# Emitting all diagonal score tiles ahead of the probability-value products in a causal attention stage

## What was changed

`_emit_score(4J + jj)` is no longer called in the loop over jj. The body that records a score tile becomes a plain loop over all 4J+4 key tiles; the put-off transposes follow it, and the four PVs follow those. (The name `_emit_score` is left as an empty function that is never called.) No operation is added or removed, and tiles and banks stay the same.

```diff
             for J in reversed(range(4)):
                 tmax = 4 * J + 4
                 def _emit_score(i):
+                    pass
+                for i in range(tmax):
                     sbk = (0, 1, 6, 7)[i % 4]
                     pS = pb[sbk]
                     pSk = f"pb{sbk}"
...
                           reads=[f"eS{i}", "dmask"], writes=[f"eS{i}"],
                           tag="diag")
-                for i in range(4 * J):
-                    _emit_score(i)
                 while pending_trmix:
                     pending_trmix.pop(0)()
                 for jj in range(4):
-                    _emit_score(4 * J + jj)
                     jg = 4 * J + jj
                     pA_ = pb[2 + jj % 2]
                     pAk = f"pb{2 + jj % 2}"
```

## What the kernel has to compute

```python
aw = jnp.einsum('bhqd,bhkd->bhqk', q, k)          # s = 2048, hd = 256
aw = jnp.where(causal, aw, jnp.finfo(aw.dtype).min)
p = jax.nn.softmax(aw, axis=-1)
attn = jnp.einsum('bhqk,bhkd->bhqd', p, v)
out = g * A_mem + (1.0 - g) * attn
```

## Where the time went without the edit

| what | us |
|---|---|
| median of 2 timed runs (4987.67 and 5386.19) | 5186.93 |
| time of the profiled execution | 5017.07 |
| span of its slowest core, core 1 | 5015.5 |
| TensorE matmul busy in that span | 3757.4 (75%) |
| VectorE busy | 1224.4 (24%) |
| ScalarE busy | 812.2 (16%) |
| spans of all cores | 4927.5 to 5015.5 |
| mean granted TensorE clock of core 1 | 0.852 |

### Its profile

The page is one execution under the profiler, slowest core; times in us unless marked ns, Lnnn a source line. Parts: engine busy times, 40 slices in busy tenths (PEclk is TensorE's granted clock), DMA queues, the critical chain, the costliest instruction groups (busy, mean ns, idle before and its releaser), DMA issues.

```text
span 5015.5 us, 54990 instructions; the slowest of 8 cores (4927.5 to 5015.5 us)
## 1 busy us (share of the span) xinstructions
PE 3757.4 (75%) x15234; PEld 1885.5 (38%) x15234; DVE 1224.4 (24%) x3325; ACT 812.2 (16%) x1639; POOL 389.4 (8%) x726
## 2 busy tenths in 40 slices
PE   5678777858877778867777488847787877858877
PEld 0223333323334445433333233324335544523333
DVE  0333343123201222122222333034202112222222
ACT  0233320020001111112222210021011111121121
POOL 0110011101100000000000011102100000000000
PEclk9889878967899998887877678968899998978877
DMA  5565522241221221131100412241321122131001
GB/s 144 201 213 163 170 90 80 85 145 46 77 84 60 75 81 39 56 103 51 34 34 18 147 46 77 86 143 50 108 88 54 44 76 80 31 117 43 26 34 51
DMA packets 193571, 420.08 MB, mean 84 GB/s; under 512 B 34306, under 2 KB 84738, under 8 KB 193282
## 3 DMA queue, kind: packets, MB, share of 16 engines
q1 hardware_dynamic: 149218, 282.29, 18.6%
q0 software_dynamic: 44064, 134.27, 7.1%
HBM read 282.23 MB, written 134.22 MB: 83 GB/s over the span
## 4 chain that ended last, share of the span: by engine, by line
PE 64%; DMA 14%; DVE 7%; issue 7%; ACT 6%; SPq 1%; DVEq 0%; ACTq 0%; POOL 0%; POOLq 0%
PE pb L434 43%; PE pb L894 10%; PE pb L387 4%; PE pb L717 3%; DMA cA<-wo_hl 2%; DMA cC<-w2t 1%; ACT cA L871 1%; PE pb L1100 1%; DMA cA<-wk_hl 1%; DMA cA<-wv_hl 1%; DMA cA<-wq_hl 1%; PE pb L1136 1%; DMA cB<-x 1%; DMA cC<-w 1%; DVE cB L1108 1%
## 5 line engine op out<-in xcount | busy, mean ns | idle before, releaser
L434 PE MATMUL pb<-cA 128*128 128x512 bf16 x7104 | 1655.5, 395 | 233.2 <-issue 64.2
L434 PEld LDWEIGHTS pb<-cA 128*128 128x128 bf16 x7104 | 715.5, 101 | 1121.3 <-issue 420.6
L894 PE MATMUL pb<-vhb,cA 128*128 128x257 f32 x2176 | 533.9, 401 | 185.5 <-DVE cA L876 163.9
L894 PEld LDWEIGHTS pb<-vhb,cA 128*128 128x128 f32 x2176 | 422.1, 199 | 316.0 <-issue 255.1
L387 PE MATMUL pb<-cC 128*128 128x512 bf16 x1536 | 373.0, 403 | 98.5 <-DVE cC L377 79.2
L871 ACT ACTIVATE cA<-pb 128x512 f32<-128x512 f32 x320 | 191.1, 597 | 1192.3 <-PE pb L434 1133.4
L434 PE MATMUL pb<-cB,mT 128*128 128x512 bf16 x1536 | 349.4, 392 | 9.0 <-DVE cB L1108 9.0
L717 PE MATMUL pb<-memz_t,cB 128*128 128x257 f32 x512 | 198.7, 547 | 155.4 <-DVE cB L707 145.5
L387 PEld LDWEIGHTS pb<-cC 128*128 128x128 bf16 x1536 | 153.3, 102 | 318.6 <-issue 170.3
L434 PE MATMUL pb<-cC 128*128 128x512 bf16 x960 | 248.2, 415 | 2.3 <-DMA vhb<-v_s 2.3
L1100 PE MATMUL pb<-idn_t,cC 128*128 128x128 f32 x256 | 99.7, 445 | 190.6 <-DVE cC L1091 120.5
(11 more groups left out here) (98 smaller groups left out, 2396.6 us busy)
## 6 DMA issues: line engine op xcount, KB each, us to landing
cC<-w SPq DMA_DIRECT2D x64, 512.0 KB, 5.0
cB<-x SPq DMA_DIRECT2D x64, 512.0 KB, 4.2
cA<-wq_hl SPq DMA_DIRECT2D x80, 256.0 KB, 6.1
cC<-w2t SPq DMA_DIRECT2D x32, 512.0 KB, 3.6
cC<-w2t SPq DMA_DIRECT2D x64, 256.0 KB, 5.1
ln_s<-cB POOLq DMA_DIRECT2D x32, 512.0 KB, 5.1
qT_s<-cB POOLq DMA_DIRECT2D x128, 128.0 KB, 2.1
am_s<-cB POOLq DMA_DIRECT2D x128, 128.0 KB, 2.0
```

Of the source, the lines that this page charges most:

```text
L434: inst = e.matmul(pq[:, 0:n_free], a, bb, start=(i == 0), stop=(i == n - 1))
L894: inst = e.matmul(pA_[:, 0:HD + 1], expS(i * 512 + jj * 128, i * 512 + jj * 128 + 128), vhb[:, i * (HD + 1):(i + 1) * (HD + 1)], start=(i ...
```

## Measured

The kernel now needs 3.4% less time.

The kernel became faster. The ratio of the times after to before is 0.9661, with a 95% interval of 0.962 to 0.9701. (Many executions fall into a slower state in which the four cores of a die run at a lower granted clock; the ratio leaves those out.) Undisturbed, the changed kernel took 4813 to 4851 us; the four lowest of the ten timed executions before took 4987.67, 4991.53, 5005.97 and 5009.55 us. The profiled executions took 5017.07 us before and 4835.5 us after.

A forecast was written before the change was run, and what follows sets the result against it. TensorE sets the pace where the change acts, stalling once per PV. Terms -164, +14 and +5 sum to -145 us; the mean before, 5002 us, less 145 to 155 gives 4852 us, range 4770 to 4935 us.

The forecast's parts named there:

- The waits that go: TensorE's idle ahead of the PVs, released by the mask, both sequences together: claimed to go with all scores first, -164 us.
- The transposes' new wait: Second pair of transposes waits about 1.84 us, not 0.97, as the last diagonal mask precedes their copies on VectorE: +14 us.
- The third PV's wait for its bank in block J = 0: Short PVs in block J = 0: VectorE frees the bank about 1.5 us after the first PV, second takes 0.9: +5 us.
- The rival, a falling clock that gives the gain back: Granted clock falls as TensorE gets denser, matmuls slow, time stays about 5000 us; chance of within 2% was 0.15.

## Review

### Why the prediction was right, and where its steps were wrong

The main cause of the outcome: each of the 128 products of probabilities with V (PVs) stood right behind the last score that it needs, so TensorE stood idle while ScalarE took the exponential and VectorE masked it. The new order took that idle time from 185.5 us to 0.0 in the profiles, and a kernel that only moved each score one place ahead, with scores and PVs still alternating, took 0.968 of the time before, against 0.966 for the change. The gain comes from hiding a latency, not from grouping like work.

The prediction gave 4852 us with 4770 to 4935 us, on a sum of about -145 us; the changed kernel took 4813 to 4851 us, and the attention stages lost 149 us. The forecast of the direction, the mechanism of the gain and the total were right, but that the sum came out so close was luck: two terms were wrong by 47 and 51 us and cancel. The centre of 4852 us also takes off 150 us where the sum gives 145, without a term for the difference.

- **The waits that go, forecast at -164 us, were about -211 us.** The step was mis-sized in two ways. It took only the idle time released by the mask and left out 21.6 us in front of the same PVs that the trace books as "issue"; the group's full idle was 185.5 us. And it took the wait from the modelled end of the last matmul to the next start. Starts are the better measure: a score at 1719.33 us and its PV at 1722.24 us lie 2.91 us apart, while scores that don't wait follow each other every 1.30 us, and a PV that doesn't wait starts 1.30 us after the score ahead of it as well (1563.66 and 1564.96 us in the kernel with each score one place ahead); so a wait costs 1.61 us and not 1.45. Over the stages that shows in 25.7 us less busy time of TensorE, which holds the effects of the clock as well. 128 times 1.6 us is 205 us, near the 211.
- **The transposes' new wait, forecast at +14 us, was +65 us.** The mechanism named was real: the masks now stand ahead of the copies in VectorE's list. With a second pair of store buffers, which leaves that order alone, the idle released by VectorE was 103.4 us against 94.1 us before, so it costs about 9 us, somewhat less than forecast. What the prediction did not see was the rest. The waits in block J = 0 had been cover for four serial stores of the block before. With them gone the copies caught up with those stores: in the changed kernel VectorE waited for them and TensorE for VectorE, and with the second pair of buffers the idle time released by VectorE fell by 53.5 us and the stages took 52 us less. With the new order in block J = 0 alone, the old one elsewhere, the transposes' idle rose by 50.2 us on core 5 and the kernel took 1.0057 of the time before (interval 1.0031 to 1.0083).
- **The third PV's wait for its bank in block J = 0, forecast at +5 us, did not appear.** In this shortest block the third PV reuses the bank of the first, and VectorE was forecast to free it too late. The PVs' idle after the change is 0.0 us. In the place read in the trace the 20 PV matmuls of that block run in 6.4 us, 0.32 us each, at a granted clock of about 0.7, which gives VectorE longer than forecast to free the bank.
- **The rival, a falling clock that gives the gain back, did not decide it.** The granted clock of the stages did go from 0.93 to 0.90, yet TensorE's busy time there fell. With two pairs of store buffers TensorE was denser still and the clock was 0.91 to 0.92. A part may have been taken back: the kernel with each score one place ahead had a clock of 0.92 to 0.93 and a busy time of 1014.8 us on core 5, 10 us less than the changed kernel's 1025.2 us. These are two traces from different executions, so the 10 us are not shown to be the clock's.

### What to carry to other kernels

Where an engine executes its list in order, put independent work between a result and the instruction that needs it. One place of lead was enough here: it put a score of 1.30 us, and for three PVs of four the PV before as well, into a wait that cost about 1.6 us, and moving everything ahead gained no more (0.9683 and 0.9661 of the time before). Before removing stalls, ask which transfers finish under them: here serial stores of a shared buffer were hidden by the stalls of a short block and cost some 50 us of idle time once they were not. Size a wait on TensorE by the distance of two starts less the distance of the same two without it, not by the idle time behind a modelled end, and count what the trace books as "issue" in front of the same instruction.

### What the runs showed of the hardware

In the places read, the granted clock is low right after the transposes, whether PVs or scores stand there. These are the windows view's rows of after on core 5: scores, transposes, the first 5 us of the PVs, the next 5 us; and then the end of the head, with the long waits, and the scores behind it. The last row is that of the kernel with each score one place ahead, where scores follow the transposes.

```profile
1563.00:1578.00 15.00, 15.00 (x71) 6.89 (x70) 1.49 (x5) 6.57 (x11) 0.00 (x0) 1.00 0.03 10
1578.00:1583.00 5.00, 1.79 (x8) 0.74 (x6) 3.39 (x14) 0.60 (x1) 0.00 (x0) 1.00 0.00 2
1583.00:1588.00 5.00, 4.91 (x16) 4.04 (x17) 0.97 (x4) 0.00 (x0) 1.08 (x2) 0.66 0.14 52
1588.00:1593.00 5.00, 5.00 (x25) 4.36 (x24) 0.86 (x3) 0.00 (x0) 1.08 (x2) 1.00 0.24 78
...
1651.00:1663.00 12.00, 1.02 (x5) 0.36 (x3) 2.42 (x9) 0.00 (x0) 1.55 (x3) 0.68 0.79 229
1663.00:1668.00 5.00, 3.55 (x9) 1.41 (x10) 2.73 (x10) 0.00 (x0) 0.54 (x1) 0.50 0.25 81
```
```profile
1590.00:1595.00 5.00, 4.73 (x15) 2.13 (x16) 1.49 (x6) 0.60 (x2) 1.08 (x2) 0.66 0.14 51
```

TensorE was busy for 1.79 of 5 us in the transposes, and the work behind them ran at 0.66. The slow stretch falls on what comes next: a PV record took 406 ns in the mean after the change, where PVs follow the transposes, and 380 ns with one score ahead, where scores do; the scores took longer there in turn, 408 to 417 ns against 386 to 388 ns. So a serial chain of small transposes seems to cost more than its own gaps. That the clock answers to how busy TensorE had been is how I read these rows; no run varied it alone.

At full clock the exponentials of consecutive scores start 1.30 us apart (1635.97 and 1637.27 us after the change), which over six matmuls is 216 to 217 ns for one of 512 columns. The Trainium skill, in TensorE: Matmul & The Clock Gate, section "Wait — 56ns, not 53.3ns?", states 215.7 ns from start to start for such matmuls when warm, and this trace agrees.

The first PV of each head stood idle for about 2.65 us before the change, 1.3 us longer than the others, and the number of semaphore waits in front of it accounts for that. Over the 128 PVs of core 5 before the change, the time from the end of the mask to the start of the PV goes with the number of waits that the trace lists ahead of it: 0.15 us with one, 0.26 us with two, 0.36 us with three, and 1.56 us with fourteen, about 0.11 us for each one more (in a few cases up to 0.1 us more than that). The fourteen belong to the first PV of a head, which reads the mask's result and thirteen newly loaded V tiles; where the trace tells when those landed, it was some 15 us or more before. In the kernel without the mask the same holds from the end of the exponential: 0.14 us with one wait, 0.47 us with four, 0.57 us with five. With each score one place ahead the first PV of a head still stood idle for 1.32 us and started 1.5 us after its mask; after the full change it waited for nothing. No run varied the number of waits alone.
